# Score matmuls of the last 64 queries by whole tiles of 128 keys instead of four column tiles of 32

## The edit

In the last chunk (`s == QS - 1`) the score matmuls, and the mask matmul of its last step, take all keys of a tile in one matmul (128, or 64 for the last tile) instead of one matmul for each 32 keys. The other chunks keep tiles of 32.

```diff
                     tiles = tiles_of(s, j)
+
+                    span = 32 if s < QS - 1 else keys
                     for k in range(heads):
                         for t, tile in enumerate(tiles):
                             col = (k * len(tiles) + t) * w
-                            for lane in range(0, keys, 32):
-                                mm = pe.matmul(bank[lane:lane + 32, col + at:col + w], k_terms[c][:, h + k, 128 * tile + lane:128 * tile + lane + 32],
+                            for lane in range(0, keys, span):
+                                mm = pe.matmul(bank[lane:lane + span, col + at:col + w], k_terms[c][:, h + k, 128 * tile + lane:128 * tile + lane + span],
                                                q_terms[:, b, h + k, at:w], start=(k + t == 0), stop=False, skip_group_check=True)
                     if diagonal(s, j):
                         mask = causal_k[:]
                         mask = bass.AP(mask.tensor, mask.offset, [list(mask.ap[0]), [0, heads], [1, keys]])
-                        for lane in range(0, keys, 32):
-                            mm = pe.matmul(scores_at(bank, s, j, heads)[lane:lane + 32, :, 0:keys], ident_b[:, lane:lane + 32], mask,
+                        for lane in range(0, keys, span):
+                            mm = pe.matmul(scores_at(bank, s, j, heads)[lane:lane + span, :, 0:keys], ident_b[:, lane:lane + span], mask,
                                            start=False, stop=True, skip_group_check=True)
```

## The computation

```python
q = q.reshape(Bq, Tq, H, HD).transpose(0, 2, 1, 3)
...
att = jnp.einsum('bhqd,bhkd->bhqk', q, k) * (1.0 / math.sqrt(HD))
causal = jnp.tril(jnp.ones((Tq, Tq), dtype=bool))
att = jnp.where(causal[None, None], att, jnp.float32(-jnp.inf))
att = jax.nn.softmax(att, axis=-1)
y = jnp.einsum('bhqk,bhkd->bhqd', att, v)
```

## Baseline

| | |
|---|---|
| median of 3 runs | 2531.3 us (2530.09 to 2537.97) |
| the profiled execution, its own time | 2530.78 us |
| span of the profiled execution | 2529.0 us |
| TensorE matmuls (PE) busy | 2241.8 us, 89% |
| TensorE weight loads (PEld) busy | 1319.3 us, 52% |
| VectorE (DVE) busy | 1651.3 us, 65% |
| ScalarE (ACT) busy | 1217.2 us, 48% |
| GpSimd (POOL) busy | 1031.9 us, 41% |
| instructions | 73252 |

### One profiled run, no edit

One profiled execution on the slowest core, in us unless ns is written; L12 is line 12 of the kernel. 1 busy time (PEld: TensorE's weight loads), 2 busy tenths in 40 slices (PEclk: granted clock), 3 DMA queues, 4 the chain that ended last, 5 costly groups with the idle time before them and its releaser, 6 DMA issues. The chain is left out here.

```text
span 2529.0 us, 73252 instructions
## 1 busy us (share of the span) xinstructions
PE 2241.8 (89%) x31853; PEld 1319.3 (52%) x31853; DVE 1651.3 (65%) x2452; ACT 1217.2 (48%) x2218; POOL 1031.9 (41%) x628
## 2 busy tenths in 40 slices
PE   4998968999899982999896999899976599999999
PEld 2555644555555562555653555555555255555554
DVE  4765767997799343667576898689624755555554
ACT  1120125777678820121113777677842455555554
POOL 1854003777477852459001677567764000000000
PEclk9999988999999985999898999999986799999999
DMA  4001264210100045000226310010033432232230
GB/s 121 2 1 52 66 186 114 53 47 14 29 21 15 8 118 161 6 1 14 104 76 177 84 48 23 23 27 17 11 76 117 141 103 81 74 103 81 73 96 15
DMA packets 169024, 163.01 MB, mean 64 GB/s; under 512 B 47508, under 2 KB 166194, under 8 KB 167442
## 3 DMA queue, kind: packets, MB, share of 16 engines
q1 hardware_dynamic: 160364, 153.94, 20.9%
q10 hardware_dynamic: 8330, 4.30, 0.8%
HBM read 112.35 MB, written 45.65 MB: 62 GB/s over the span
## 5 line engine op out<-in xcount | busy, mean ns | idle before, releaser
L1210 ACT ACTIVATE probs<-banks 128x512 f32<-128x512 f32 (+1 forms) x1300 | 708.0, 580 | 203.1 <-PE banks L1297 137.1
L1164 POOL TENSOR_TENSOR pairs<-probs 128x1024 f32<-128x1024 f32 (+1 forms) x288 | 655.2, 2282 | 297.7 <-ACT probs L1210 218.6
L1222 DVE TENSOR_REDUCE top<-banks 128x3 f32<-128x1536 f32 (+5 forms) x364 | 576.5, 1584 | 160.3 <-PE banks L1276 88.3
L1297 PE MATMUL banks<-q_terms,k_terms 97*32 97x256 f16 (+2 forms) x11552 | 480.3, 262 | 21.4 <-issue 12.9
L1316 PE MATMUL banks<-probs,values 128*32 128x256 f32 (+2 forms) x5792 | 403.4, 356 | 16.6 <-issue 13.6
L1297 PEld LDWEIGHTS banks<-q_terms,k_terms 97*32 97x32 f16 x11552 | 241.6, 96 | 227.2 <-ACT probs L1210 111.2
L398 POOL TENSOR_TENSOR scores<-biased,nmask 112x1008 f32<-112x1008 f32 x112 | 235.4, 2108 | 179.3 <-DVE biased L498 123.8
L1825 PE MATMUL banks<-xs,w_sb 128*128 128x448 f16 x1344 | 275.1, 355 | 8.0 <-DVE xs L1753 5.3
L1847 PE MATMUL banks<-hid,w_sb 128*128 128x448 f16 x1344 | 272.4, 353 | 0.0
L1223 DVE TENSOR_REDUCE top<-banks 128x1 f32<-128x512 f32 (+5 forms) x364 | 226.5, 622 | 0.0
L1765 DVE SCALAR_TENSOR_TENSOR weighed<-gel,up_h,comb_b 128x896 f32<-128x896 f32 x112 | 129.0, 1152 | 144.5 <-ACT gel L1660 144.2
(11 more groups left out here) (191 smaller groups left out, 2550.1 us busy)
## 6 DMA issues: line engine op xcount, KB each, us to landing
comb_b<-comb_rows SPq DMA_DIRECT2D x14, 1792.0 KB
parts<-split SPq DMA_DIRECT2D x56, 224.0 KB, 3.1
q_terms<-parts SPq DMA_DIRECT2D x144, 64.0 KB
wide<-in_x SPq DMA_DIRECT2D x4, 1568.0 KB, 8.6
keys<-in_x SPq DMA_DIRECT2D x4, 1568.0 KB, 8.6
stream_rows<-tiles SPq DMA_DIRECT2D x2, 3136.0 KB, 13.9
v_rows<-v_tile SPq DMA_DIRECT2D x56, 112.0 KB, 3.0
tiles_again<-stream_rows SPq DMA_DIRECT2D x14, 448.0 KB, 10.1
```

Source lines behind the costliest of these rows:

```text
L1164: pool.tensor_tensor(pairs[:, n % PAIRS, :, 0:w], probs[:, step % STEPS, :, 0:w], probs[:, (step + 1) % STEPS, :, 0:w], ALU.add).then_inc( ...
L1210: act.activation(probs[0:keys, step % STEPS, h:h + heads, at:w], scores_at(ps[ST[slot[u] % len(ST)]], s, j, heads), ACT.Exp, scale=rate).t ...
L1222: dve.tensor_reduce(top[0:rows, r % 2, 0:HC - 1, kb], banks[0:rows, TRIO:TRIO + HC - 1, 0:w], AX.X, ALU.max).then_inc(max_done, 1)
L1297: mm = pe.matmul(bank[lane:lane + 32, col + at:col + w], k_terms[c][:, h + k, 128 * tile + lane:128 * tile + lane + 32], q_terms[:, b, h + ...
```

## A guess before measuring

TensorE, through its own work and the arrival of its instructions, was taken to bound the kernel. 20 to 25 us idle gone less 5 to 13 us gives a 7 to 20 us gain, likeliest 14: 2517 us (2505 to 2531).

## On the chip

The kernel now needs 1.1% less time.

The kernel with the change takes 2504.4 us (median of 4 runs, 2500.98 to 2509.92) against 2530.7 us before (now of 4 runs): 26.3 us less, a ratio of 0.989 with a 95% interval of 0.9863 to 0.9917. It is faster, and by more than was forecast (2517 us, 2505 to 2531).

The account below looks back on a forecast made before the run.

Parts of the forecast that it names:

- The idle time by "issue" goes, 20 to 25 us: Last chunks of 64 queries: of 25.6 us TensorE idle before score and value matmuls, 20 to 25 us should go.
- Whole tiles give back 0.1 to 0.25 us a step, 5 to 13 us in all: Last chunks: lost four-wide running and array changes twice a step cost 0.1 to 0.25 us, over 52 steps 5 to 13.
- A running burst does 32 narrow score matmuls in 0.36 us: Last chunk before the change: 32 score matmuls (8 whole tiles) run from 1857.47 to 1857.83 us, 11 ns each.
- Weight loads of 128 columns are not much dearer than of 32: Score matmuls' weight loads: recorded with 98 ns for 128 columns against 96 ns for 32, so loading should not grow much.
- The way to the other side: Last chunks: 400 whole-tile loads not overlapping, 39 us instead of 25.3, 52 steps losing 31 us; about 2537 us; slower 0.08.
- The chunks were bound by TensorE and the arrival of its instructions: Last chunks: TensorE bounds, itself bound by its work and instruction arrival, some 34 ns a matmul against 11 ns running.

## Review

### Why the prediction was right in its mechanism and too small in its gain

The main cause of the gain is the number of TensorE's instructions. In the four chunks of 64 queries the matmuls were so short that the engine used its instructions faster than they arrived: 128 matmuls with their weight loads came every 3.5 to 4.3 us, about 28 ns a matmul, and the engine stood idle in between. Each burst began 2.2 to 2.9 us behind the start of a packet of 16.4 KB, 256 instructions, on the instruction queue. The change takes 1172 matmuls out of these chunks, and they shrink from 91.2 to 63.3 us while TensorE's busy time falls by only 1.9 us.

That it is the number and not the form was shown from both sides. With the narrow form of before and one column tile of four computed (three quarters of these scores left out), as few matmuls as with the change, the kernel took 2500.0 us. With whole tiles and the removed matmuls replaced by others of 8 columns it took 2539.1 us, slightly more than before (part of that at a low granted clock, 0.70 to 0.86 as the mean of a chunk). And with the same number of them added to the kernel before it took 2562.9 us, the four chunks 123.5 us where 28 ns a matmul had given 124.

The prediction was a sum: 20 to 25 us of idle time go, the whole tiles give 5 to 13 us back, so 7 to 20 us are gained. Point by point:

- *The idle time by "issue" goes, 20 to 25 us.* Right in kind, a little low. Summed over the four chunks it was 28.5 us before and is 2.4 us after, 26.0 us gone. The prediction read it from the score and value groups only (25.6 us) and took something off for what would be left.
- *Whole tiles give back 0.1 to 0.25 us a step, 5 to 13 us in all.* This is the step that failed, not in the price but in what was set beside it: the whole price was deducted, and the busy time that starving itself adds was put at nothing. The price is real. At a clock of 1.00, with the engine busy throughout, four steps took 3.64 us with whole tiles and 2.88 us with the column tiles of before, 0.19 us a step. Yet TensorE's busy time in the four chunks did not rise by 5 to 13 us; it fell from 61.4 to 59.5 us, since starving had filled it: the last matmul of a burst is recorded as busy for some 0.25 us while the next is not there yet, and part of the work ran at a lower clock (0.93, 0.84, 1.00 and 0.76 as means of the four chunks; 0.98 to 1.00 after). From one matmul's start to the next the four chunks of before hold 23 waits of over 0.5 us, 34.82 us together, 5.65 us of it recorded as busy; the change leaves two, 2.86 us together. So 31.96 us of waiting went, where 20 to 25 us of idle time had been set, and all the rest grew by 4.12 us (by 1.6 us in the one chunk at a clock of 1.00 before and after): 31.96 - 4.12 = 27.84 us. How the difference between 0.19 us a step and those 4.12 us divides between the clock and other terms was not measured. The Trainium skill, "TensorEngine Tiling (Array Packing)", section "Tiling Modes", says that a change of tiling mode drains the engine; the trace fits that, with 0.57 instead of 0.45 us for eight value matmuls that the change left as they were, behind whole tiles instead of column tiles.
- *A running burst does 32 narrow score matmuls in 0.36 us.* That was read from their weight loads, which ran ahead; by the matmuls' own starts it was 0.28 us at a clock of 1.00, 9 ns each. The sum did not use it.
- *Weight loads of 128 columns are not much dearer than of 32.* Right: 98 ns recorded each, and 35 ns each once they overlap. The way to the other side, loads of 98 ns one after another and 2537 us, did not come about.
- *The chunks were bound by TensorE and the arrival of its instructions.* Right: ScalarE, VectorE and GpSimd had the same work before and after (their busy sums differ by 0.4 us at most), and no wait of theirs took the place of the idle time that went.

The granted clock was a companion and not the cause. In the kernel before it went from 1.00, in a piece of 3.57 us in which the engine was busy for 1.57 us, to 0.64 and 0.50 in the two pieces behind it; after the change it stayed at 0.98 to 1.00 over these chunks; but while instructions arrived too slowly, a burst took 3.47 us at 0.50 as at 0.66. In the last 5.06 us of a chunk of before the engine was busy for 4.56 us at 0.64; what the clock cost there was not separated. Where many short matmuls were added to whole tiles, it became a cost of its own: 10.57 us of busy time in 11.02 us, at a clock of 0.55.

How much of the remaining 63.3 us is still the arrival of instructions was not tried. The only idle time by "issue" left after the change is 1.21 us in each chunk of the second head group.

### What to carry to other kernels

Count the instructions of a stretch as well as its work: idle time by "issue" that returns every 128 matmuls is a bill by the instruction (here about 28 ns for a matmul with its weight load). Four concurrent narrow matmuls, at some 9 ns each while they run (32 in 0.28 us), are less work than one wide one (42 ns, and the changes of form behind it), and dearer all the same once a stretch of them goes on; here the first wait came after some 105 matmuls in the chunks of the first head group and after some 208 in those of the second. With 64 columns each, narrow column tiles starved; the 9216 of this kernel with 256 columns each had only 0.8 us of "issue" before them. And where an engine starves, neither the idle time nor the busy time of the profile is the whole story: part of the waiting stands in the busy time. Set the time at which the instructions arrive (before) against the work that is left (after), both from start to start, instead of taking a side effect off the idle time alone.

### What the runs showed of the hardware that was not expected

- The supply of instructions keeps its own time: bursts of 256 instructions every 3.5 to 4.3 us, each 2.2 to 2.9 us behind the start of a packet of 16.4 KB on the instruction queue, much the same at full and at half TensorE clock and for matmuls of 8 or 64 columns.
- Behind a starved burst (1.57 us busy of 3.57) the granted clock was 0.64, and 0.50 in the piece after that, the lower of its two levels (1.2 GHz); where the starved pieces were followed by more work, that work ran at 0.55 of full speed for 11 us.
- Whole tiles of 128 columns of weights and 64 streamed columns follow each other every 42 ns (eight in 0.34 us), at a clock of 1.00; the 32 column tiles that they replace took 0.28 us. With the changes between the two forms, a step took 0.19 us more than with column tiles alone.
